# Cross-attention block on one core: V's layout and loads, the order of SyncE's transfers, a second bank for O, and the queue of Wo's stores

**Profile.** The page is one execution under the profiler, slowest core; times in us unless marked ns, Lnnn a source line. Parts: engine busy times, 40 slices in busy tenths (PEclk is TensorE's granted clock), DMA queues, the critical chain, the costliest instruction groups (busy, mean ns, idle before and its releaser), DMA issues.

```text
span 1519.2 us, 20234 instructions
## 1 busy us (share of the span) xinstructions
PE 1478.4 (97%) x6624; PEld 1194.7 (79%) x6624; DVE 1146.3 (75%) x1349; ACT 893.7 (59%) x1894; POOL 525.2 (35%) x364
## 2 busy tenths in 40 slices
PE   6999999999999999999999999999999999999999
PEld 5666788788888788888787788877778787787887
DVE  6345788687878787878866787878878787777843
ACT  4456645454545455546675776766667666666721
POOL 5334000000000000000123675666766566766741
PEclk9999999999999999999999999999999999999999
DMA  7699865566565656565489887777887887888842
GB/s 272 208 384 390 295 219 182 200 208 214 193 215 191 218 180 229 180 208 175 145 270 337 259 254 237 239 226 230 241 258 238 228 248 212 238 250 244 246 145 72
DMA packets 305736, 348.52 MB, mean 229 GB/s; under 512 B 37216, under 2 KB 178656, under 8 KB 305632
## 3 DMA queue, kind: packets, MB, share of 16 engines
q1 hardware_dynamic: 305632, 347.23, 71.7%
HBM read 198.26 MB, written 145.75 MB: 226 GB/s over the span
## 4 chain that ended last, share of the span: by engine, by line
PE 57%; DMA 12%; SPq 10%; issue 7%; DVE 6%; POOL 5%; ACT 4%; DVEq 0%; ACTq 0%; POOLq 0%
PE banks L1169 18%; PE banks L1170 17%; PE banks L1171 17%; DMA p_by_key<-p_scratch 4%; SPq L469 4%; PE banks L1198 3%; POOL p_parts L650 3%; DMA out<-c_out 3%; SPq L489 2%; DMA probs<-s_scratch 2%; DVE a_ring L955 2%; ACT probs L799 2%; POOL probs L644 1%; DVE parts L961 1%; DMA wo_split_scratch<-wo_ring 1%
## 5 line engine op out<-in xcount | busy, mean ns | idle before, releaser
L1169 PE MATMUL banks<-parts,a_ring 128*128 128x512 f32 x1792 | 701.7, 392 | 12.0 <-DVE a_ring L955 11.3
L1171 PE MATMUL banks<-parts,a_ring 128*128 128x512 f32 x1792 | 698.1, 390 | 0.0
L1170 PE MATMUL banks<-parts,a_ring 128*128 128x512 f32 x1792 | 698.0, 390 | 0.0
L1169 PEld LDWEIGHTS banks<-parts,a_ring 128*128 128x128 f32 x1792 | 336.7, 188 | 89.1 <-DVE a_ring L955 18.3
L1171 PEld LDWEIGHTS banks<-parts,a_ring 128*128 128x128 f32 x1792 | 336.7, 188 | 70.9
L1170 PEld LDWEIGHTS banks<-parts,a_ring 128*128 128x128 f32 x1792 | 336.9, 188 | 68.9
L799 ACT ACTIVATE probs<-probs,neg_max 128x64 f32<-128x64 f32 x1024 | 258.7, 337 | 1.7 <-DVE neg_max L1061 1.7
L1047 DVE TENSOR_TENSOR c_out<-banks,c_out 128x1024 f32<-128x1024 f32 x159 | 192.7, 1212 | 85.7 <-PE banks L1171 59.5
L650 POOL TENSOR_TENSOR p_parts<-p_by_key,p_parts 128x512 fp32r<-128x512 f32 x112 | 163.0, 1456 | 213.2 <-ACT p_parts L808 213.0
L955 DVE TENSOR_TENSOR a_ring<-a_sum,a_ring 128x1024 fp32r<-128x1024 f32 x128 | 185.6, 1450 | 66.7 <-ACT a_ring L735 66.3
L735 ACT CAST a_ring<-a_sum 128x1024 fp32r<-128x1024 f32 x128 | 134.3, 1050 | 164.8 <-PE banks L1171 132.7
(11 more groups left out here) (76 smaller groups left out, 1309.6 us busy)
## 6 DMA issues: line engine op xcount, KB each, us to landing
xq<-x_t SPq DMA_DIRECT2D x32, 1024.0 KB, 6.5
s_scratch<-c_out SPq DMA_DIRECT2D x64, 512.0 KB, 3.1
probs<-s_scratch SPq DMA_DIRECT2D x128, 256.0 KB, 3.8
c_out<-x SPq DMA_DIRECT2D x64, 512.0 KB, 5.0
out<-c_out SPq DMA_DIRECT2D x63, 512.0 KB, 4.7
b_raw<-m_scratch SPq DMA_DIRECT2D x29, 1024.0 KB, 6.7
m_scratch<-m_stage SPq DMA_DIRECT2D x16, 1792.0 KB, 13.9
p_scratch<-p_turned SPq DMA_DIRECT2D x448, 64.0 KB, 2.6
```

The costliest lines, as they stand in the source:

```text
L1169: pe.matmul(to, wl, mh, start=first, stop=False, skip_group_check=joined)
L1170: pe.matmul(to, wh, ml, start=False, stop=False, skip_group_check=joined)
L1171: return pe.matmul(to, wh, mh, start=False, stop=last, skip_group_check=joined)
```

**Old kernel.**

| what | value |
|---|---|
| median of 3 runs (lowest, highest) | 1524.88 us (1522.81, 1528.76) |
| the profiled execution's own time, and its span | 1520.95 us, 1519.2 us |
| PE busy, share of the span | 1478.4 us, 97% |
| DVE, ACT, POOL busy | 1146.3, 893.7, 525.2 us |
| granted clock of TensorE, mean | 0.998 |
| HBM read and written | 198.26 and 145.75 MB, 226 GB/s over the span |

**Computes.**

```python
a = layer_norm(ctx, gamma, beta)
Q, K, V = heads(x @ Wq.T), heads(a @ Wk.T), heads(a @ Wv.T)
scores = einsum('bhtd,bhsd->bhts', Q, K) * 64 ** -0.5
attn = softmax(where(mask, scores, -inf), axis=-1)
out = einsum('bhts,bhsd->bhtd', attn, V)          # heads joined again
return x + tanh(gate) * (out @ Wo.T)
```

**Modification.** V goes to a scratch layout in which the high and the low part of each chunk lie side by side; it is stored by eight transfers a half instead of two, and loaded by four transfers a batch instead of sixteen, in two groups of four chunks. The residuals of x (`load_quad`) are asked for in other, mostly later, slots. In a slot on SyncE, the loads of turned probabilities now stand at the head, the loads of scores ahead of the residuals and the stores of probabilities last. A unit's softmax begins 12 slots ahead of its split (9 for the first 16 units) instead of 11; its fetch comes 9 slots after that start instead of 8; there are three turned buffers instead of two, and seven score buffers instead of eight. O of the units after the first 16 alternates between banks 6 and 7. The stores of Wo's split pieces go from SyncE's queue to ScalarE's.

```diff
-    PROBS = 8
-    TURNED = 2
+    PROBS = 7
+    TURNED = 3
...
-    v_scr = nc.dram_tensor("v_scratch", [2, B * S, D], F32, kind="Internal").ap()
+    v_scr = nc.dram_tensor("v_scratch", [B * S, NC, 2, P], F32, kind="Internal").ap()
...
-        v_diag = at("v_diag", 120, [P, 2, NC, P], F32R)
+        v_diag = at("v_diag", 120, [P, NC, 2, P], F32R)
...
-        MAX, EXP, SUM, TURN, FETCH, AHEAD = 0, 2, 4, 6, 8, 11
+        MAX, EXP, SUM, TURN, FETCH = 0, 2, 4, 6, 9
+        AHEAD_PE, AHEAD = 9, 12
...
+        SOFT = []
+        for u in range(UNITS):
+            SOFT.append(split_slot(u) - (AHEAD_PE if u < ON_PE else AHEAD))
+            if u > 0:
+                SOFT[u] = max(SOFT[u], SOFT[u - 1] + 1)
+
         def soft_slot(u):
-            return split_slot(u) - AHEAD
+            return SOFT[u]
...
+        def o_bank(u):
+            return banks[:, 7 if u < ON_PE or u % 2 else 6, :]
...
@@ SyncE: store_v, load_v
                 for part in range(2):
-                    sp.dma_start(v_scr[part, :, half * HD:(half + 1) * HD].rearrange("(i p) n -> p i n", p=P),
-                                 v_out[half][:, part].bitcast(F32)).then_inc(v_stored[half], 16)
+                    for i in range(CT):
+                        sp.dma_start(v_scr[i * P:(i + 1) * P, HC * half:HC * (half + 1), part, :],
+                                     v_out[half][:, part, i, :].rearrange("p (g e) -> p g e", g=HC).bitcast(F32)
+                                     ).then_inc(v_stored[half], 16)
...
-            def load_v(b, g):
+            def load_v(b, four):
                 for h in range(2):
                     rr = slice(h * HEAD, (h + 1) * HEAD)
-                    for part in range(2):
-                        src = v_scr[part, b * S:(b + 1) * S, 2 * g * P:(2 * g + 2) * P].rearrange(
-                            "s (g e) -> s g e", g=2)[:, :, rr]
-                        sp.dma_start(v_diag[rr, part, 2 * g:2 * g + 2, rr].bitcast(F32), src).then_inc(v_in[g], 16)
+                    src = v_scr[b * S:(b + 1) * S, 4 * four:4 * four + 4, :, rr].rearrange("s g t e -> s (g t) e")
+                    to = v_diag[rr, 4 * four:4 * four + 4, :, rr].rearrange("s g t e -> s (g t) e")
+                    sp.dma_start(to.bitcast(F32), src).then_inc(v_in[four], 16)
...
@@ SyncE: after_product and slot
                     store_quad(n, 3)
-                    if ROUNDS <= nxt < 2 * ROUNDS:
-                        load_quad(nxt, 1)
...
                     store_quad(n, 0)
-                    if ROUNDS <= nxt < 2 * ROUNDS:
-                        load_quad(nxt, 3)
...
-                if k == P1 and ROUNDS <= n < 2 * ROUNDS:
-                    load_quad(n, 2)
...
+                for u in units(soft_slot, z - FETCH):
+                    if u >= ON_PE:
+                        fetch_p(u)
                 if g == 0 and s > 0:
                     after_product((s - 1) // 7, (s - 1) % 7)
                 if g == 0:
-                    for w in wo_pieces(s - 1):
-                        store_wo_split(w)
...
-                if g == 1 and k == P4 and ROUNDS <= n + 1 < 2 * ROUNDS:
-                    load_quad(n + 1, 0)
+                for u in units(soft_slot, z + 3):
+                    load_s(u)
+                if g == 1 and ROUNDS <= n + 1 < 2 * ROUNDS:
+                    if k == P2:
+                        load_quad(n + 1, 1)
+                    if k == P4:
+                        load_quad(n + 1, 0)
+                if g == 0 and k == P1 and n >= ROUNDS:
+                    load_quad(n, 3)
+                if g == 1 and k == P5 and n >= ROUNDS:
+                    load_quad(n, 2)
...
                 for u in units(soft_slot, z - TURN):
                     if u >= ON_PE:
                         store_p(u)
-                for u in units(soft_slot, z - FETCH):
-                    if u >= ON_PE:
-                        fetch_p(u)
-                for u in units(soft_slot, z + 3):
-                    load_s(u)
...
@@ ScalarE
+            def store_wo_split(w):
+                c, h = w // 7 // 2, w // 7 % 2
+                act.wait_ge(wo_lo_made, w + 1)
+                nc.scalar.dma_start(wo_scr[WO_ORDER[w % 7], :, :, c, h * QW:(h + 1) * QW],
+                                    wo_ring[:, w % 3].bitcast(F32)).then_inc(wo_split_stored[w % 3], 16)
...
-                to, src = xq[:, y % 3, j % HC, :], banks[:, 7, :]
+                to, src = xq[:, y % 3, j % HC, :], o_bank(u)
...
             for s in range(STEPS):
                 if s + 1 < STEPS:
                     split_a_hi(s + 1)
+                for w in wo_pieces(s - 1):
+                    store_wo_split(w)
...
@@ TensorE
-                wait(pe, o_made, u)
-                if j % 2 == 0 and m % 2 == 0:
-                    pe.wait_ge(v_in[j // 2], 64 * (m // 2 + 1))
-                three(banks[:, 7, :], [v_diag[:, t, j, :] for t in range(2)], [p_parts[:, u % 2, t, :] for t in range(2)],
+                wait(pe, o_made, u if u < ON_PE else u - 1)
+                if j % 4 == 0 and m % 2 == 0:
+                    pe.wait_ge(v_in[j // 4], 32 * (m // 2 + 1))
+                three(o_bank(u), [v_diag[:, j, t, :] for t in range(2)], [p_parts[:, u % 2, t, :] for t in range(2)],
                       True, True).then_inc(o_done, 1)
```

More of the change, by code:

```diff
@@ L77, in xattn_kernel @@
         p_parts = at("p_parts", 112, [P, 2, 2, HT], F32R)
-        v_diag = at("v_diag", 120, [P, 2, NC, P], F32R)
+        v_diag = at("v_diag", 120, [P, NC, 2, P], F32R)
         probs = at("probs", 200, [P, PROBS, HT])
-        p_turned = [at("p_turned0", 216, [P, HT]), at("p_turned1", 128, [P, HT])]
+        p_turned = [at(f"p_turned{i}", kib, [P, HT]) for i, kib in enumerate((214, 216, 128))]
         p_by_key = at("p_by_key", 130, [P, BY_KEY - 1, HT])
@@ L174, in xattn_kernel @@
         v_zeroed = sem("v_zeroed")
-        v_in = sems("v_in", 4)
+        v_in = sems("v_in", 2)
         s_in = sems("s_in", PROBS)
@@ L385, in load_wo_quarter @@
                                  ).then_inc(wo_quarter_in[i % 2], 16)
[L387 to L391, removed]
             def load_x(y):
@@ L500, in after_product @@
                 done = 3 * n if scores_round else 3 * ROUNDS + 7 * (n - ROUNDS) + k + 1
-                nxt = n + 1
                 if k == P3:
@@ L575, in slot @@
                     for i in range(2):
-                        sp.wait_ge(v_stored[i], 32)
-                    for pair in range(4):
-                        load_v(0, pair)
+                        sp.wait_ge(v_stored[i], 128)
+                    for four in range(2):
+                        load_v(0, four)
                 for u in units(evac_slot, z):
                     m, j = u // 8, u % 8
-                    if m % 2 == 1 and j % 2 == 1 and m + 1 < ROUNDS:
+                    if m % 2 == 1 and j % 4 == 3 and m + 1 < ROUNDS:
                         sp.wait_ge(o_done, u + 1)
-                        load_v(m // 2 + 1, j // 2)
+                        load_v(m // 2 + 1, j // 4)
                 for u in units(soft_slot, z - TURN):
@@ L745, in split_b_hi @@
                 elif rnd == 0 and q == 4:
-                    act.wait_ge(v_stored[0], 32)
+                    act.wait_ge(v_stored[0], 128)
                 elif rnd == 0 and q == 6:
@@ L752, in split_b_hi @@
                 elif rnd == 0 and q == 12:
-                    act.wait_ge(v_stored[1], 32)
+                    act.wait_ge(v_stored[1], 128)
                 if k == P1:
@@ L1075, in turn_blocks @@
                 wait(dve, p_stored[v % TURNED], 64 * (v // TURNED))
-                if v == 1:
+                if v == TURNED - 1:
                     dve.wait_ge(b_lo_made, 14 * B)
```

**Forecast.** TensorE was taken to bound the kernel at full clock. Gains of 10 us less 1 us for a crowded softmax took 1524.9 us to 1516 us, with a range of 1507 to 1525 us.

**After the run.** New time over old: 0.9897, so faster.

The changed kernel takes 1508.78 us (median of 4 runs, 1504.33 to 1509.71); the kernel before took 1523.99 us in the runs beside them. The ratio is 0.9897, 95% interval 0.9869 to 0.9924: faster by 0.8 to 1.3%. The profiled execution took 1509.71 us, with a span of 1507.9 us against 1519.2 us before.

The account below looks back on a forecast made before the run.

Parts of the forecast that it names:

- where its chain begins: On SyncE's queue: 68.6 us of waits before residual loads for their buffer's store; later residuals take most of it away.
- 10 us of gains: Output rounds: 5.0 us at O's copy, half of 5.9 us unexplained idle time, 2 us of matmuls starting late.
- 1 us of losses: Taken off the gains for a crowded softmax at unit 16.
- What bounds, and how much there is to win: TensorE bounds at full clock; output rounds lose 11.4 us in 400 us, about 20 us from 760 to 1450 us, at most.
- gives back half of it: Of the about 20 us lost in the output rounds, the change was counted to win 10 us.
- ScalarE's 178.4 us of waiting: ScalarE waits for turned probabilities, 2.0 us a unit, because SyncE is late, and hands the next operand and O's bank on late.
- The second bank for O, 5.0 us: In the output rounds 5.0 us of TensorE's idle time end at O's copy; the second bank removes most of it.
- Wo's stores "give little": Moving Wo's stores off SyncE gives little, since they leave it where TensorE is already busy.
- its fewer issues "give little": V's twelve fewer issues a batch on SyncE's queue give little.
- The crowded start of the softmax: At unit 16 a crowded softmax costs 1 us.
- its strongest way to a slower time: Residuals asked for later land too late; VectorE and TensorE wait about 2 us more in each of 16 rounds: 1550 us.

**Why the prediction was right in direction and range, and wrong where its chain begins.**

The forecast was 1516 us, 1507 to 1525 us; measured were 1508.78 us. Direction and range held; the gain was 15.2 us between the medians, where 9 us were forecast, and several steps behind that sum were wrong. That the total still fell inside the range is partly luck: in the two traces the forecast's 10 us of gains were 28.3 us, and its 1 us of losses was 17.1 us.

- **What bounds, and how much there is to win: right, with a floor set too high.** TensorE bounded, and the output rounds (16 to 31) started fewer matmuls in 200 us (853 and 847) than the scores' rounds (875). The forecast took 875 for the best rate and called 20 us over the output rounds the most that the change could give back. The changed kernel starts 884 in both kinds of round; by that rate 1700 matmuls take 384.6 us, 15.4 us were lost in 400 us, and about 27 us in 690 us, an estimate. The scores' rounds had a loss of their own hidden in the yardstick. Before 760 us, where the forecast expected next to nothing, 8.0 us were won (rounds 3, 9 and 14) and 8.3 us lost (up to round 1).

- **That it gives back half of it: wrong.** The forecast counted 10 us. From round 18 to 29 the changed kernel lost nothing any more: 522.24 us against 542.57 us, 20.3 us.

- **The main cause: the longer lead of the softmax, for which the forecast had no term.** A unit of the softmax (512 rows by two heads) starts 12 slots of 3.1 us ahead of its split by ScalarE instead of 11, with three turned buffers instead of two, so VectorE has transposed it 23.2 us ahead of its matmul with V instead of 19.5 us, and the fetched probabilities land before ScalarE wants them (a median of 12.6 us ahead of the matmul, against 5.3 us). ScalarE's 178.4 us of waiting, 89 waits of 2.0 us (the forecast took them for one in every unit; 110 units were split in that time), became 7.9 us. Added to the kernel before together with the new order in a slot, and with nothing else, the lead took rounds 18 to 29 to 522.9 us, all but 0.6 us of the gain. With the order alone put back into the changed kernel they stayed at 522.24 us, with lead and order put back they rose to 528.9 us. The parts overlap: without lead and order the others still won 13.7 of those 20.3 us, so no undoing of one part shows the whole gain. The lead without the new order was not added to the kernel before, and what the third buffer does without the extra slot was not separated. The same part gave the 3.0 us of round 14 (45.9 us again with lead and order put back, 42.8 us with the order alone); the first 16 units, which start there, got a lead of 9 slots instead of 11. The Trainium skill, page "DMA: Bandwidth & Descriptors", section "Rules for kernel authors", advises to issue a transfer early and wait for its semaphore late. The trace agrees, with the fetch issued 15.8 us ahead instead of 9.2 us.

- **The step that failed: the chain's beginning.** The forecast began it at SyncE's 68.6 us of waits before residual loads and counted on their new slots. With the residual loads alone put back, SyncE had none of these waits from 880 to 1440 us, and rounds 18 to 29 stayed at 522.24 us. With lead and order put back, and the residuals left in their new slots, 63.6 us of them were there again. And with the order alone put back SyncE waited 29.0 us for them, with rounds 18 to 29 still at 522.24 us. The wait followed from the lateness. What the forecast missed may be that ScalarE's wait closes a circle: ScalarE also makes the exponentials of later units, so a late split makes a late turn, a late store and a late fetch. This reading fits the unit's times but was not run by itself.

- **The second bank for O, 5.0 us: the wait was real and larger, but the lead removes it too.** That ScalarE, kept by its waits, hands the bank of O (a unit's product with V) on late is what the trace of the kernel before shows: 15 products with V in rounds 18 to 29 began 0.10 to 0.14 us after the copy out of the bank had ended, 12.2 us late in all. The 5.0 us are only the idle time that the profile names after that copy. With O in one bank again the changed kernel took 1508.11 us and rounds 18 to 29 took 522.24 us, since with the longer lead the copy is early. With lead and order put back and two banks kept, no such product began late, and 8 of 96 began before the copy of the unit before had ended. So the bank most likely stands behind most of the 13.7 us above, which no run shows by itself.

- **Wo's stores "give little": wrong, they gave 5.0 us.** The argument was that TensorE was busy in the scores' rounds, but rounds 3 and 9 took 41.18 and 40.00 us where the others took 38.08 us. On SyncE's queue these stores stood behind waits of their own round, and ScalarE waited for the ring that they empty (from 0 to 760 us of the kernel before):

```profile
ACT wo_ring L769 <- DMA wo_split_scratch<-wo_ring: 32.6, 23, 6.6
```

  In the changed kernel that wait is gone, and rounds 3 and 9 take 38.08 us; with the stores back on SyncE, beside other parts put back, they took 42.44 and 38.55 us. The Trainium skill, page "DMA: Bandwidth & Descriptors", section "Rules for kernel authors", says that spreading transfers over issuing engines does not add bandwidth and saves only time on the issuing sequencer. The trace shows no more bandwidth either (202 GB/s before and 199 after, from 300 to 500 us, where TensorE bounds), but what the move saved here was waiting behind other transfers of the list, ScalarE's 32.6 us.

- **V: its fewer issues "give little", and the stores were not priced: wrong.** The stores of V's first half took 14.73 us of SyncE's queue in eight issues, where two took 4.38 us; M's next transfer left 10.4 us later, and the stretch up to round 1 grew by 8.3 us. Counted from the first of these stores, round 1 came 4.7 to 7.6 us later in all traces with eight issues than in those with two. With V alone put back rounds 16 and 17 grew by 5.7 us, since there the four loads in place of sixteen do count. In sum V's part was worth nothing that the times show: 1507.83 us without it.

- **The crowded start of the softmax: right in kind, wrong in size.** The forecast took 1 us for it, and rounds 16 and 17 lost 8.8 us. With lead and order put back they took 92.8 us instead of 101.9 us, with the order alone 102.6 us, so the lead costs this. To gain three slots of lead at unit 16, units start closer together there, on seven score buffers instead of eight. From 720 us on SyncE waited 34.7 us for TensorE's transposes before it could load scores (17.3 us before the change), with residual loads behind that. In the changed kernel, SyncE's two issues, then VectorE, then TensorE (start, duration, in brackets the idle time before it):

```profile
807.99 0.36 SPq L468 DMA_DIRECT2D probs<-s_scratch  x1
808.39 0.51 SPq L501 DMA_DIRECT2D c_out<-x  x1
```

```profile
813.49 1.23 DVE L1058 TENSOR_TENSOR c_out<-banks,c_out 128x1024 f32<-128x1024 f32 x1 [4.69 <-PE banks L1182]
...
817.16 0.68 DVE L1094 TENSOR_TENSOR p_parts<-banks,p_parts 128x512 fp32r<-128x512 f32 x1
```

```profile
817.99 1.09 PE L1248 MATMUL banks<-ident,probs 128*128 128x128 f32 x4 [4.56 <-DVE p_parts L1094]
```

  VectorE's row names TensorE as what ended its idle time; the chain that ended last has the residual there, which took until 813.41 us to land:

```profile
808.39 5.02 DMA c_out<-x
```

  So a residual asked for at 808.39 us reaches its addition at 813.49 us, VectorE's split of an earlier unit follows at 817.16 us, and TensorE has idled 4.56 us. This is the mechanism that the forecast priced as its strongest way to a slower time, 1550 us if it came in each of 16 rounds (2 us in each are 32 us, which lead from 1516 to 1548 us); in the changed kernel it cost TensorE time in round 16. With the residuals put back rounds 16 and 17 still took 101.3 us: there a residual was asked for at 807.55 us, again behind a load of scores, and TensorE idled 4.52 us. So the residuals' new slots are not its cause; whether the buffers or the spacing are was not separated.

**What to carry to other kernels.**

Where an in-order list of transfers is late, ask which wait starts the lateness and which follow from it: the longest one in the queue may vanish by itself once the others are early. Where an engine waits about 2 us for most units of a software pipeline, try one slot (here 3.1 us) more lead before moving transfers about; a second buffer at the far end may hide part of the same lateness, so undoing one of the two shows little. Give the start of the pipeline its own price, since units that catch up crowd every engine. Lay the same matmuls of two traces side by side round by round: a total that moves 1% can hold gains of 28 us and losses of 17 us.

**What the runs showed of the hardware that was not expected.**

Issues of the same kind of transfer on one queue have no fixed price. The sixteen stores of V took from 0.36 to 2.59 us of SyncE's queue each, the eight of the first half 14.73 us and the eight of the second 5.93 us, with a DMA share of 0.79 in the stretch from 100 to 300 us; fewer, larger transfers of the same bytes were cheaper to issue (two in 4.38 us for the first half and 0.91 us for the second, in the kernel before).

A short idle time of TensorE cost more than itself here. Around the stall at 818 us the granted clock was 0.91 (length, PE busy, matmuls, clock, DMA share, GB/s):

```profile
800.00:820.00 20.00, 15.44 (x70) 0.91 0.95 324
```

After 4.56 us without work the matmuls started 0.43 us apart until 823 us, the lower of the two clock levels (1.2 GHz), against 0.227 us at 2.4 GHz before. By these rows the stall cost about 2 us more than its idle time, an estimate (some ten starts, 0.2 us each).
